# Softmax attention: the value products of a head pair in two parts, the reciprocal of the sums in PSUM, and new orders of work on four engines

**Profiler page.** One profiled execution on the slowest core, in us unless ns is written; L12 is line 12 of the kernel. 1 busy time (PEld: TensorE's weight loads), 2 busy tenths in 40 slices (PEclk: granted clock), 3 DMA queues, 4 the chain that ended last, 5 costly groups with the idle time before them and its releaser, 6 DMA issues. The chain is left out here.

```text
span 2717.7 us, 74884 instructions
## 1 busy us (share of the span) xinstructions
PE 2407.2 (89%) x30926; PEld 2080.7 (77%) x30926; DVE 1907.8 (70%) x2467; ACT 1493.9 (55%) x2070; POOL 1771.2 (65%) x1225
## 2 busy tenths in 40 slices
PE   5999999999899999488889888898988888859998
PEld 3999999999865665277778777777877777749998
DVE  4888888888752665657777677677767777745554
ACT  2666666666512444156666566665656666624443
POOL 2888888888614888257767667766766777722222
PEclk9999999999989999789999999999999999969999
DMA  4545454445192444211110111011011101041000
GB/s 113 180 136 157 140 156 136 158 139 156 45 282 76 134 132 137 66 47 48 48 48 25 48 48 47 26 47 48 28 45 47 48 26 47 25 150 38 8 8 14
DMA packets 92036, 224.56 MB, mean 83 GB/s; under 512 B 13589, under 2 KB 61954, under 8 KB 87778
## 3 DMA queue, kind: packets, MB, share of 16 engines
q1 hardware_dynamic: 60480, 193.17, 22.7%
q10 hardware_dynamic: 28082, 19.13, 2.3%
q0 software_dynamic: 3216, 8.29, 1.0%
HBM read 193.23 MB, written 27.33 MB: 81 GB/s over the span
## 5 line engine op out<-in xcount | busy, mean ns | idle before, releaser
L1488 POOL TENSOR_TENSOR a_ring<-a_ring,a_tops 125x1792 f32<-125x1792 f32 x128 | 513.3, 4033 | 286.0 <-ACT a_tops L1545 286.0
L1528 ACT COPY a_ring<-a_s 125x1792 f32<-125x1792 f32 x192 | 318.3, 1658 | 202.2 <-PE a_s L1703 202.2
L435 POOL TENSOR_TENSOR l_rows_lo<-l_raw,l_rows_hi 125x512 fp32r<-125x512 f32 x192 | 273.1, 1422 | 105.7 <-ACT l_rows_hi L470 105.7
L1538 ACT ACTIVATE a_ring<-a_ring 125x1792 f32<-125x1792 f32 x192 | 322.7, 1700 | 1.0 <-POOL a_ring L1488 1.0
L438 POOL TENSOR_TENSOR l_phik_lo<-l_phif,l_phik_hi 125x512 fp32r<-125x512 f32 x192 | 297.9, 1551 | 11.8 <-ACT l_phik_hi L476 11.8
L534 DVE TENSOR_TENSOR l_ctxT_lo<-l_rawT,l_ctxT_hi 128x500 fp32r<-128x500 f32 x192 | 213.5, 1112 | 95.9 <-ACT l_ctxT_hi L453 95.8
L80 PE MATMUL l_k<-T_Wk_lo,l_ctxT_hi 128*125 128x256 f32 x768 | 224.9, 293 | 36.1 <-DVE l_phif L551 26.3
L1582 DVE TENSOR_TENSOR a_val<-a_a,bv 125x512 f32<-125x512 f32 x192 | 132.1, 688 | 160.8 <-PE a_a L80 160.7
L1733 PE MATMUL a_x<-a_ring,a_val 125*17 125x56 f32 x12288 | 181.7, 218 | 68.3 <-issue 62.9
L1703 PE MATMUL a_s<-a_qbd,a_keyT 32*125 32x112 f32 x6144 | 226.7, 282 | 15.4 <-issue 10.7
L80 PE MATMUL a_a<-T_wv_lo,a_ctxT_hi 128*125 128x256 f32 x768 | 234.2, 305 | 2.5 <-issue 1.7
(11 more groups left out here) (307 smaller groups left out, 6947.2 us busy)
## 6 DMA issues: line engine op xcount, KB each, us to landing
l_rawT<-in_ctxT SPq DMA_DIRECT2D x32, 1500.0 KB, 6.2
a_rawT<-in_ctxT SPq DMA_DIRECT2D x32, 1500.0 KB, 6.2
l_raw<-in_ctx SPq DMA_DIRECT2D x32, 1344.0 KB
e_wall<-in_L_ffn_w_gate_up SPq DMA_DIRECT2D x8, 1024.0 KB, 14.0
W_hi<-e_xn ACTq DMA_DIRECT2D x32, 192.0 KB, 2.3
W_lo<-e_xn ACTq DMA_DIRECT2D x32, 192.0 KB, 3.0
l_raw<-in_ctx SPq DMA_DIRECT2D x32, 156.0 KB
e_xb<-sorted_x SPq DMA_DIRECT2D x35, 129.0 KB, 2.1
```

The costliest lines, as they stand in the source:

```text
L435: pool.tensor_tensor(rows.lo[:, sl, 0:D], raw[u][:, sl, :], rows.hi[:, sl, 0:D].bitcast(F32), ALU.subtract).then_inc(rows_lo, 1)
L1488: pool.tensor_tensor(now, now, tops[:, :, :].unsqueeze(2).to_broadcast([CH, 4, 4, TT]), ALU.subtract).then_inc(shifted_late, 1)
L1528: act.copy(chunks_flat(scores_of(u, k, g)), s_bank[0:CH, :, 0:TG]).then_inc(s_copied, 1)
L1538: act.activation(now, now, ACT.Exp).then_inc(exp_done, 1)
```

**Old kernel.**

| | before |
|---|---|
| time, median of 3 | 2720.78 us (2718.15 to 2728.79) |
| profiled execution, its own time | 2719.58 us |
| its span, granted TensorE clock | 2717.7 us, 0.954 |
| busy share of the span: PE, DVE, ACT, POOL | 89%, 70%, 55%, 65% |
| value products, first and last start | 1197.7 and 2413.1 us |
| value products L1733, matmul: count | 12288 (384 a batch) |
| exponential L1538: one | 1700 ns |
| copy of the maxima L1545: one | 533 ns |

**Task.**

```python
def _L1_xattn_ref(x, cond, wq, bq, wkv, bkv, wp, bp):       # x (32,56,256), cond (32,1500,256), 16 heads of 16
    q = _qdq(x) @ _qdq(wq).T + bq
    kv = cond @ wkv.T + bkv
    k, v = jnp.split(kv, 2, axis=-1)
    ...
    attn = jax.nn.softmax(jnp.einsum('bnhd,bmhd->bhnm', q, k) * scale, axis=-1)
    o = jnp.einsum('bhnm,bmhd->bnhd', attn, v).reshape(B, N, C)
    out = _qdq(o) @ _qdq(wp).T + bp
    return out
```

**Modification.**

- TensorE's value products X of a half are now two steps (X00, X01, X10, X11), one for the even and one for the odd head of each pair, 96 matmuls each. The first of the two waits for the exponentials group by group as its chunks need them, where one wait for all three stood ahead before.
- The reciprocal of the sums is written into a free part of the PSUM bank that holds the sums, and the two multiplications read it there.
- A value copy of VectorE waits until all value products of two batches earlier are done, since the new order makes more value pieces of the batch after.
- The four orders are new. SHIFTS is a new name for the number of groups whose maximum VectorE subtracts, and it is 1 as before.

```diff
 TENSOR_ORDER = (
-    "F0' V1 V3 S10 V2 K12 T0 S11 +K00 M0 "
-    "X1' S12 V5 +K01 V4 F1' +S00 +V0 +K10 +S01 "
-    "T1 +K02 M1 X0 +S02 +K11 "
+    "S02 K11 V4 V3 F0' S10 V5 +K00 S11 X10' "
+    "T0 +K10 M0 X11' S12 +K01 +V0 +V2 F1' +S00 "
+    "+K12 +V1 +S01 X00 T1 +K02 M1 X01 "
 ).split()
 SCALAR_ORDER = (
-    "K11 E10' E11' C10 E12' C11 K12 Z0 +K00 O1' "
-    "C12 E00 +K01 E01 +C00 E02 +C01 Z1 +K02 +K10 "
-    "O0 +C02 "
+    "+K00 C11 +K10 Z0 O1' C12 +K01 E00 E01 +C00 "
+    "E02 +K12 +C01 +K02 Z1 O0 +C02 +K11 E10 E11 "
+    "+C10 E12 "
 ).split()
 VECTOR_ORDER = (
-    "P0 U1' J0 V1 V3 M0 V2 D0' R0 P1 "
-    "U0 V5 J1 V4 D1' M1 +V0 R1 "
+    "P1 U00 J1 +V0 +V2 D1' M1 R1 +P0 +V1 "
+    "U10 +J0 +V4 +V3 D0 +M0 +V5 +R0 "
 ).split()
 GPSIMD_ORDER = (
-    "C1 U01' U02' C2 Q1 U11' U12' +Q0 +C0 "
+    "C1 C2 U01' Q0 U02' +C0 U11' Q1 U12' "
 ).split()
...
+SHIFTS = 1
...
-        outs, inv = c.sb("a_outs", [P, TT]), c.sb("a_inv", [P, TT])
+        outs = c.sb("a_outs", [P, TT])
...
-        sums_at = slice(256, 256 + TT)
+        sums_at, inv_at = slice(256, 256 + TT), 256 + TT
...
             def score_copy(b, u, k, g):
...
                 if not isinstance(freed, int) or freed > 0:
-                    act.wait_ge(x_full, freed)
+                    act.wait_ge(x_full, 2 * freed)
...
             def keep(b, k):
 
                 n = KC * b + k
-                act.wait_ge(x_full, n + 1)
+                act.wait_ge(x_full, 2 * (n + 1))
...
                 wait_piece(dve, a_full, w, b)
+                wait(dve, x_full, 2 * KC * (b - 1))
...
-                dve.reciprocal(inv[:, :], x_bank[:, sums_at]).then_inc(inv_done, 1)
+                dve.reciprocal(x_bank[:, inv_at:inv_at + TT], x_bank[:, sums_at]).then_inc(inv_done, 1)
                 dve.wait_ge(inv_done, n + 1)
                 for r, to in enumerate((K["attT"], K["odd"])):
                     at = slice(r * L, (r + 1) * L)
-                    dve.tensor_tensor(to[:, k, bass.ds(b * L, L)], outs[:, at], inv[:, at], ALU.mult).then_inc(out_done, 1)
+                    dve.tensor_tensor(to[:, k, bass.ds(b * L, L)], outs[:, at], x_bank[:, inv_at + r * L:inv_at + (r + 1) * L], ALU.mult).then_inc(out_done, 1)
...
-            def values(b, u, k):
+            def values(b, u, k, r):
 
                 n = KC * b + k
-                pe.wait_ge(exp_done, HALF * (n + 1))
-                wait(pe, out_done, 2 * n)
-                if k == 0:
-                    wait_pieces(b, [f"V{g}" for g in range(NP)])
-                for r in range(2):
-                    for ch in range(NC):
-                        for j in range(4):
-                            mm = pe.matmul(x_bank[j * PW:j * PW + HV, r * L:(r + 1) * L], val[u % 2][:, ch, 8 * k + 2 * j + r, :],
-                                           scores_of(u, k, ch // 4)[:, j, ch % 4, r * L:(r + 1) * L], start=(ch == 0), stop=(ch == NC - 1))
+                if r == 0:
+                    wait(pe, out_done, 2 * n)
+                    if k == 0:
+                        wait_pieces(b, [f"V{g}" for g in range(NP)])
+                for ch in range(NC):
+                    if r == 0 and ch % 4 == 0:
+                        pe.wait_ge(exp_done, HALF * n + ch // 4 + 1)
+                    for j in range(4):
+                        mm = pe.matmul(x_bank[j * PW:j * PW + HV, r * L:(r + 1) * L], val[u % 2][:, ch, 8 * k + 2 * j + r, :],
+                                       scores_of(u, k, ch // 4)[:, j, ch % 4, r * L:(r + 1) * L], start=(ch == 0), stop=(ch == NC - 1))
                 mm.then_inc(x_full, 1)
```

More of the change, by code:

```diff
@@ L1532, in exp @@
                 n = KC * b + k
-                if g == 0:
-                    act.wait_ge(shifted, n + 1)
+                if g < SHIFTS:
+                    act.wait_ge(shifted, SHIFTS * n + g + 1)
                 else:
-                    act.wait_ge(shifted_late, (KG - 1) * n + g)
+                    act.wait_ge(shifted_late, (KG - SHIFTS) * n + g - SHIFTS + 1)
                 now = chunks_flat(scores_of(u, k, g))
@@ L1543, in keep_tops @@
                 act.wait_ge(m_full, n + 1)
-                wait(act, shifted_late, (KG - 1) * n)
+                wait(act, shifted_late, (KG - SHIFTS) * n)
                 act.copy(tops[:, :, :], m_bank[0:CH, 0:TG].rearrange("p (j n) -> p j n", j=4)).then_inc(tops_kept, 1)
@@ L1613, in row_maximum, with shift @@
                 dve.tensor_reduce(mx[:, :], m_bank[0:TT, 0:4 * CH].rearrange("p (j n) -> p j n", j=4), AX.X, ALU.max).then_inc(mx_done, 1)
-            def shift(b, u, k):
+            def shift(b, u, k, g):
                 dve.wait_ge(tops_kept, KC * b + k + 1)
-                now = scores_of(u, k, 0)
+                now = scores_of(u, k, g)
                 dve.tensor_tensor(now, now, m_bank[0:CH, 0:TG].rearrange("p (j n) -> p j n", j=4).unsqueeze(2).to_broadcast([CH, 4, 4, TT]),
@@ L1644, in batch @@
                     elif w[0] == "U":
-                        shift(of, at, int(w[1]))
+                        shift(of, at, int(w[1]), int(w[2]))
                     elif w[0] == "D":
@@ L1710, in turn_maximum @@
                 pe.wait_ge(most_done, n + 1)
-                wait(pe, shifted, n)
+                wait(pe, shifted, SHIFTS * n)
                 for j in range(4):
@@ L1752, in batch @@
                     elif w[0] == "X":
-                        values(of, at, int(w[1]))
+                        values(of, at, int(w[1]), int(w[2]))
                     elif w[0] == "F":
```

**Predicted.** The prediction took TensorE, 87% busy between 1200 and 2400 us, as the bound. Gains of 1.5, 1.1 and 0.8 us less 0.2 us make 3.2 us a batch, times 32 is 102 us: 2620 us, range 2550 to 2695.

**After the run.** Run time went down by 6.0%.

The changed kernel takes 2559.34 us (median of 4, 2553.82 to 2561.72) against 2719.47 us beside it: a ratio of 0.9402, 95% interval 0.9375 to 0.9428. The profiled execution has a span of 2559.7 us at a granted clock of 0.958. The value products now run from 1196.9 to 2255.6 us, 1058.7 us where they took 1215.4 us before: 156.7 of the 158.0 us of the span lie in this stage.

What follows compares the result with a forecast made beforehand.

Steps and rivals of the forecast that it cites:

- A long run of small matmuls outruns the supply of instructions: Inside the value products: halving the run with key pieces between lets instruction feeding catch up; 1.5 of 2.2 us a batch back.
- TensorE's wait for the reduction ahead of the transposes: Ahead of the transposes of the maximum, TensorE waits for VectorE's reduction; 1.1 of 1.7 us a batch come back.
- off the path: VectorE's first multiplication loses about 1 us of 1.3 us if that wait is for SBUF; VectorE isn't the bottleneck.
- this distance: Between a half's last scores and its transpose of the maximum: six steps or more, about 8 us, enough for copy, join, reduction.
- less 0.2 us: New waits on TensorE that the change would bring, 0.2 us a batch, taken off the gain.
- the clock term: TensorE's clock falls after pauses, costing about 1.6 us a batch; 0.8 us of that come back.
- The rival, that the value products wait for late exponentials: Value products wait 2 us a batch and the clock falls after: about 2770 us; chance of slower 0.08.

**Why the prediction was right, and where its sum was too small.**

The change made the kernel 160 us faster (2719.47 to 2559.34 us, ratio 0.9402, 0.9375 to 0.9428), where 2620 us was predicted with a range of 2550 to 2695. The main cause is that TensorE no longer waits for its own instructions in the middle of its value products: in the trace the idle time there, put down to issue, fell from 53.5 us to 0.0 in 24 batches. Two things in the change bring that about. The products are split into runs of 96 matmuls with other work between, and the new orders place the 1500 KB context load where it does not hold up instructions. A second cause, the end of TensorE's wait for VectorE's reduction, is worth about 56 us by itself in the old orders.

- **A long run of small matmuls outruns the supply of instructions: right.** With the new orders kept and only the two steps put back into one run of 192 (the first step stands later for it), the kernel took 2726.21 us, ratio 1.0023, and the pauses came back. They are no waits for data: in the kernel before a run has no wait in its middle, and with unchanged orders each pause has the same number of matmuls left one turn of the loop later (62, 39, 17, before as with only the reciprocal moved). The trace shows what ends them: in the kernel before, each of the 42 pauses over 0.4 us between 1395.8 and 2200 us ends 1.2 to 2.0 us after a packet of the instruction queue landed. Value products spend instructions fastest: 96 matmuls and 96 weight loads in 1.38 us are 139 a us, a key piece of 12 in some 1.4 us is 9 a us. From the pause with 62 matmuls left to the next with 39 left TensorE issues 375 matmuls, 750 instructions with the weight loads, and three instruction packets start. The Trainium skill ("Runtime: NRT & Kernel Launch", Instruction fetch mechanics) says that instructions come in blocks of 256, 16 KiB each, over a DMA queue of the sequencer; by that three blocks would be 768, as an estimate, with 18 for what the count leaves out. The trace agrees: three packets there, and on the page of the profile 3.72 MB in 227 packets, 16.4 KB each. The same section of the Trainium skill calls the crossing of a block mostly hidden; here it is not, with 0.7 to 3.0 us at a pause.
- **The part that the prediction did not see: the context load makes those pauses long.** With joined products and the new orders, a pause (the loop's jump aside) was 0.6 to 1.7 us alone and 3.7 to 4.5 us with the 1500 KB load in flight: there the instruction packet started only after TensorE had stopped, 4.5 to 5.2 us after the load's issue. With the load cut to 62.5 KB the latter were 1.2 to 1.5 us and the time fell from 2726 to 2624 us (ratios 1.0023 and 0.9682). So the 167 us lost by joining are not the price of the long run alone: with the small load in both, joining cost about 3% (ratio 0.9682 against 0.9376), and the rest came with the load. In the kernel before itself the load met fewer pauses: six of the 36 inside the value products, 15.0 of the 53.5 us, ended within 9 us of a load's issue. What the load cost there was not measured. This also settles what the new orders bring beyond the split. The old orders with split products and the reciprocal in PSUM took 2635.43 us; with the small load as well, 2557.87 us, the time of the change. The changed kernel itself gained nothing clear from a small load (2550.47 us, ratio 0.9376 against 0.9402). Against those split old orders the new ones move the load. There it was issued 0.2 to 0.6 us ahead of both value product steps; in three of four batches it now is issued 0.8 to 0.9 us into the last step, so that it falls on scores, key and value pieces.
- **TensorE's wait for the reduction ahead of the transposes goes: right, and sized at 1.1 of 1.7 us a batch; all of it went.** It had two cures in the change. In the kernel before, moving the reciprocal to PSUM alone cut the first multiplication from 1317 to 213 ns, the wait from 1.7 to 0.2 us a batch, and the time to 2656.16 us, ratio 0.9783 (0.9767 to 0.98), about 56 us. The prediction took this for off the path, as VectorE was only 73% busy, but in one of the two halves of a batch the multiplications stand right ahead of the reduction that TensorE waits for. With the new orders the transposes come late enough anyway: putting the reciprocal back into SBUF left 2560.98 us, the time of the change. So the gains don't add up; each covers part of the other. The prediction's count of this distance was too low, on the safe side: it had six steps, about 8 us, between the last scores of a half and its transposes; there are nine, 11.0 us, where the half that waited had 9.7 us of work and 2.1 us of waiting before. The reduction now ends 1.2 us ahead of the transposes.
- **The sum: 2.3 us a batch too small.** It counted 3.2 us a batch: 1.5 of the 2.2 us of pauses in the products, 1.1 of the 1.7 us, 0.8 us of clock, less 0.2 us. A batch went from 39.0 to 33.5 us, 5.5 us. The two waits went whole (3.9 us). TensorE's busy time fell by 1.7 us for the same matmuls, where 0.8 us was counted for the clock. The granted clock rose from 0.96 to 0.97 between 1200 and 2200 us; the busy time at the lower of its two levels fell from 3.1 to 1.7 us a batch, which is worth about half of that difference, 0.7 us. So the clock term was about right; 0.7 us were missing in the pauses, 0.6 us in the wait for the reduction, and a term of about 1 us a batch was not in the sum at all. That last one goes with the new orders and not with the clock: with the old orders, split products and the small load the clock stood at 0.99 and a batch was still 32.8 us busy, with the new orders and the small load 32.3 us at 0.97. By what the new orders save it is not settled. The jump's pause took back some: before, 13.8 us ahead of the sums in 24 batches, now 26.4 us ahead of the scores.
- **The rival, that the value products wait for late exponentials, did not come true.** There was no idle time ahead of them in the middle of the stage. It came close: the prediction gave this path about 12 us of TensorE work, the trace 12.4 us, and the last exponential of a half ended only 0.6 us ahead of its first value product. In the last ramp of the stage TensorE did wait for exponentials, 8.2 us in all.

**What to carry to other kernels.**

Where TensorE's idle time stands inside a run of one instruction form and its releaser is "issue", look whether the pauses repeat at the same place of the program, and whether a packet of the instruction queue landed just before each ends: then the engine is short of instructions. Here it helped to cut the dense runs of tiny matmuls, put long matmuls between, and lay the large loads beside those long matmuls. An engine that is idle a quarter of the time can still be on the path: look at what stands right ahead of the instruction that the bound engine waits for.

**What the runs showed of the hardware.**

- TensorE's instructions came in packets of 16.4 KB, and TensorE went on 1.2 to 2.5 us after a packet had landed.
- A large data load held up the instruction supply of TensorE: the same pause took 1.2 us without and 4.1 us with a 1500 KB load in flight, at a mean DMA share of only 0.12. The instruction packet started late and took no longer (0.9 to 1.0 us).
- A loop's jump cost TensorE 2.5 to 3.0 us in the kernel before, where a key piece stands ahead of it, and 1.0 to 2.6 us there with only the reciprocal moved. It cost 4.3 to 5.2 us in the new orders, where value products stand ahead of it; cutting the load left it at 4.6 to 4.9 us with joined products.
- A VectorE multiplication of 128x56 of the kernel before took 1317 ns on the mean with both operands in SBUF, and 213 ns with one in PSUM. The Trainium skill ("SBUF — State Buffer", SBUF: two separate sides) says that a VectorE operation with two SBUF inputs and a GpSimd operation that reads SBUF lock each other out for a whole instruction. The trace agrees: GpSimd was 70% busy there, 61 of the 64 multiplications ended 70 to 80 ns behind a GpSimd instruction, and the three that had none beside them took 0.22 us.
